# Rotated queries and keys with their two 64-dimension parts exchanged: the sine product whole on DVE, the cosine product in halves on GpSimd

### What does this kernel compute?

```python
def _rotate_half(x):
    d = x.shape[-1] // 2
    return jnp.concatenate([-x[..., d:], x[..., :d]], axis=-1)
...
q = q * cos + _rotate_half(q) * sin
k = k * cos + _rotate_half(k) * sin
...
scores = jnp.einsum('bqhd,bkhd->bhqk', q, k) * scale
...
attn = jax.nn.softmax(scores, axis=-1)
out = jnp.einsum('bhqk,bkhd->bqhd', attn, v).reshape(b, s, NH * HD)
return out @ Wo.T
```

### What does the change do?

The rotated tile is stored with its lower and upper 64 dimensions exchanged, for queries and keys alike. The sine table already has the layout that the unshifted product needs, so the sine product reads and writes the same partitions and is one DVE operation over 128 partitions instead of two over 64. The cosine product now crosses from one half of the partitions to the other and becomes two GpSimd operations over 64 partitions. GpSimd also waits for all its own earlier operations before it, and for its first product before the second.

```diff
@@ GpSimd, the rotation @@
                         pool.wait_ge(proj_taken, now(k, len(ROPES), r + 1))
-                        pool.wait_ge(turn_split, now(k, len(ROPES), r - 1))
-                        nc.gpsimd.tensor_tensor(turned[r % 2][:], taken[r % 2][:], cos[:, pos], ALU.mult).then_inc(cos_made, 1)
-                        pool.wait_ge(cos_made, now(k, len(ROPES), r + 1))
+                        pool.wait_ge(turn_made, made["turn"])
+                        pool.wait_ge(turn_split, made["split"])
+                        if not first:
+                            pool.wait_ge(x_split, made["x"])
+                            pool.wait_ge(w_split, made["w"])
+                            pool.wait_ge(wo_split, made["wo"])
+                        nc.gpsimd.tensor_tensor(turned[r % 2][0:64], taken[r % 2][64:128], cos[64:128, pos], ALU.mult).then_inc(cos_made, 1)
+                        pool.wait_ge(cos_made, 2 * now(k, len(ROPES), r) + 1)
+                        nc.gpsimd.tensor_tensor(turned[r % 2][64:128], taken[r % 2][0:64], cos[0:64, pos], ALU.mult).then_inc(cos_made, 1)
+                        pool.wait_ge(cos_made, 2 * now(k, len(ROPES), r + 1))
+                        made["turn"] += 1
                         pool.wait_ge(sin_made, now(k, len(ROPES), r + 1))
                         nc.gpsimd.tensor_tensor(turned[r % 2][:], turned[r % 2][:], turn_sin[r % 2][:],
                                                 ALU.add).then_inc(turn_made, 1)
@@ VectorE, the sine product @@
                         dve.wait_ge(proj_taken, now(k, len(ROPES), r + 1))
                         dve.wait_ge(turn_made, now(k, len(ROPES), r - 1))
-                        nc.vector.tensor_tensor(turn_sin[r % 2][0:64], taken[r % 2][64:128], sin[64:128, pos], ALU.mult)
-                        nc.vector.tensor_tensor(turn_sin[r % 2][64:128], taken[r % 2][0:64], sin[0:64, pos],
-                                                ALU.mult).then_inc(sin_made, 1)
+                        nc.vector.tensor_tensor(turn_sin[r % 2][:], taken[r % 2][:], sin[:, pos], ALU.mult).then_inc(sin_made, 1)
```

More of the change, by code:

```diff
@@ L303, in _ @@
             pool.sem_inc(wo_split, SPLITS)
-            for s in (cos_made, turn_made, turn_split):
-                pool.sem_inc(s, len(ROPES))
+            pool.sem_inc(cos_made, 2 * len(ROPES))
+            pool.sem_inc(turn_made, len(ROPES))
+            pool.sem_inc(turn_split, len(ROPES))
+            made = {"turn": len(ROPES), "split": len(ROPES)}
+            for name, positions in (("x", SPLIT_X), ("w", SPLIT_W), ("wo", SPLIT_WO)):
+                made[name] = SPLITS + sum(runs(at(positions, n), SPLITS, True, False) for n in range(FIRST, FIRST + STEPS))
             pool.memset(ident[:], 0.0).then_inc(const_step, 1)
@@ L328, in body @@
                         nc.gpsimd.tensor_tensor(lo, turned[r % 2][:], hi.bitcast(F32), ALU.subtract).then_inc(turn_split, 1)
+                        made["split"] += 1
                     use = fill_at(n - 1)
@@ L342, in body @@
                         lower_parts(pool, nc.gpsimd, k, n, first, last)
+                        for name, positions in (("x", SPLIT_X), ("w", SPLIT_W), ("wo", SPLIT_WO)):
+                            made[name] += runs(at(positions, n), SPLITS, first, last)
             run_rounds(pool, body)
```

### Where does the old version spend its time?

One profiled execution on the slowest core, in us unless ns is written; L12 is line 12 of the kernel. 1 busy time (PEld: TensorE's weight loads), 2 busy tenths in 40 slices (PEclk: granted clock), 3 DMA queues, 4 the chain that ended last, 5 costly groups with the idle time before them and its releaser, 6 DMA issues. The chain is left out here.

```text
span 1536.7 us, 27801 instructions
## 1 busy us (share of the span) xinstructions
PE 1285.1 (84%) x8732; PEld 1129.8 (74%) x8732; DVE 1049.6 (68%) x2092; ACT 854.6 (56%) x1875; POOL 705.7 (46%) x718
## 2 busy tenths in 40 slices
PE   4899899899899899899999896123289799999966
PEld 3698798798798798798898796122155799999954
DVE  3777777777777777777777774800012799999956
ACT  3566565655565555665565553500011799999942
POOL 3433534533533534534334310277700688888850
PEclk9999999999999999999999996565579899999989
DMA  6320130110221110322100001042200888888868
GB/s 218 97 71 1 50 122 23 39 63 1 85 87 53 35 37 1 110 63 70 44 1 1 1 1 32 28 103 101 100 0 0 247 260 265 259 259 264 261 206 276
DMA packets 100291, 151.26 MB, mean 98 GB/s; under 512 B 10410, under 2 KB 73038, under 8 KB 100196
## 3 DMA queue, kind: packets, MB, share of 16 engines
q1 hardware_dynamic: 89156, 124.75, 26.9%
q0 software_dynamic: 11040, 25.30, 4.8%
HBM read 92.51 MB, written 62.46 MB: 101 GB/s over the span
## 5 line engine op out<-in xcount | busy, mean ns | idle before, releaser
L484 DVE TENSOR_REDUCE neg_max<-scores 128x1 f32<-128x256 f32 (+7 forms) x256 | 192.8, 754 | 178.7 <-PE scores L596 178.5
L402 ACT ACTIVATE pt_hi<-pt 128x512 fp32r<-128x512 f32 (+3 forms) x384 | 174.8, 490 | 242.3 <-PE pt L605 240.3
L452 DVE TENSOR_TENSOR pt_lo<-pt,pt_hi 128x512 fp32r<-128x512 f32 (+3 forms) x384 | 201.6, 553 | 24.8 <-ACT pt_hi L402 19.1
L524 PE MATMUL o_ps<-pt_hi,v_hi 128*128 128x256 f32 (+1 forms) x640 | 194.9, 304 | 27.1 <-DVE o_lo L460 26.4
L375 ACT ACTIVATE probs<-scores,neg_max 128x256 f32<-128x256 f32 (+7 forms) x256 | 190.1, 743 | 30.3 <-DVE neg_max L484 29.6
L336 POOL TENSOR_TENSOR turned<-taken,cos 128x512 f32<-128x512 f32 x80 | 107.7, 1347 | 169.7 <-ACT taken L385 169.5
L525 PE MATMUL o_ps<-pt_lo,v_hi 128*128 128x256 f32 (+1 forms) x640 | 180.8, 283 | 0.0
L526 PE MATMUL o_ps<-pt_hi,v_lo 128*128 128x256 f32 (+1 forms) x640 | 180.2, 282 | 0.0
L605 PE MATMUL pt<-ident,probs 128*128 128x128 f32 x1152 | 170.0, 275 | 10.2 <-ACT probs L375 7.3
L339 POOL TENSOR_TENSOR turned<-turned,turn_sin 128x512 f32<-128x512 f32 x80 | 102.5, 1282 | 132.1 <-DVE turn_sin L493 132.1
L328 POOL TENSOR_TENSOR q_lo<-turned,q_hi 128x512 fp32r<-128x512 f32 x64 | 82.8, 1294 | 174.5 <-ACT q_hi L412 174.5
(11 more groups left out here) (186 smaller groups left out, 3653.2 us busy)
## 6 DMA issues: line engine op xcount, KB each, us to landing
rows_dram<-empty SPq DMA_DIRECT2D x32, 919.1 KB
up_raw<-in_up SPq DMA_DIRECT2D x69, 368.0 KB
x_in<-rows_dram SPq DMA_DIRECT2D x68, 258.0 KB
parts<-results_dram SPq DMA_DIRECT2D x16, 768.0 KB, 9.9
down_raw<-in_down SPq DMA_DIRECT2D x69, 128.0 KB
down_raw<-in_down_tail SPq DMA_DIRECT2D x69, 112.0 KB
w_raw<-in_w SPq DMA_DIRECT2D x8, 768.0 KB, 7.7
x_raw<-in_xT SPq DMA_DIRECT2D x8, 512.0 KB, 4.7
```

Source lines behind the costliest of these rows:

```text
L402: nc.scalar.activation(pt_hi[m // 2 % 2][:, a:z, P * (m % 2):P * (m % 2) + P], pt_ps[c % 2][:, 0:P * (z - a)].rearrange("p (k q) -> p k q" ...
L452: nc.vector.tensor_tensor(pt_lo[m // 2 % 2][part], pt_ps[c % 2][:, 0:P * (z - a)].rearrange("p (k q) -> p k q", q=P), pt_hi[m // 2 % 2][pa ...
L484: nc.vector.tensor_reduce(neg_max[:, n % 4:n % 4 + 1], scores_ps[n % 2][:, score_cols(n)], AX.X, ALU.max, negate=True).then_inc(max_made, 1)
L524: nc.tensor.matmul(out, lh, rh, start=first, stop=False)
```

### What were the times without the change?

| | |
|---|---|
| time, median of 3 runs | 1539.1 us (1538.41 to 1540.33) |
| profiled execution, its own time | 1538.6 us |
| its span | 1536.7 us |
| PE busy | 1285.1 us (84%) |
| DVE busy | 1049.6 us (68%) |
| ACT busy | 854.6 us (56%) |
| POOL (GpSimd) busy | 705.7 us (46%) |
| 100 to 900 us (800 us of attention): PE / DVE / ACT / POOL busy | 754.9 / 600.6 / 476.6 / 328.1 us |
| TensorE granted clock in these 800 us | 0.98 to 0.99 |

### Faster or slower?

Faster: a run takes 2.2% less time than it did.

The changed kernel took 1507.1 us (median of 8 runs, 1503.5 to 1507.8) against 1540.7 us (8 runs, 1537.8 to 1545.4): a ratio of 0.9776, 95% interval 0.9761 to 0.9791, or 33.6 us faster. The forecast was 1520 us with a range down to 1509. The profiled execution took 1501.6 us, its span 1499.1 us; it is the fastest of this kernel's runs, so the profile shows some 3 us more gain than the medians.

What follows compares the result with a forecast made beforehand. The prediction took TensorE to bound attention; about 18 to 20 us fewer TensorE waits for DVE, with GpSimd's second product hidden, took the kernel from 1540.7 us to 1520 us, range 1509 to 1534 us.

Steps and rivals of the forecast that it cites:

- TensorE bounds attention, and the gain is in its waits for DVE: Attention, 100 to 900 us: TensorE busy 754.9 us, at most some 45 us of idle to win, most of it waiting for DVE.
- 18 to 20 us of TensorE's waits: Whole of attention: some 40 TensorE waits for DVE, mean 0.85 us, each expected to lose 0.5 us.
- the mean of 783 ns: DVE's sine operations before the change were put at 841 and 783 ns; one of the two was to go.
- the granted clock as near full: TensorE in attention, 100 to 900 us: clock taken as near full, with no gain counted for it.
- GpSimd's second product fits into its wait and costs nothing: GpSimd: second cosine product, 1.33 us in each of 80 rotations (106 us), fits into 121.5 us of waits; sum no later.
- the strongest way to a slower kernel: Neighbouring rotations: GpSimd's chain slips, its added time stretches DVE's sine; 1 us lost at 16 places, 1555 us; slower 0.07.
- 0.8 us of DVE time a rotation: DVE: one of two sine operations goes, the other takes about 840 ns; 0.8 us earlier behind 80 rotations, 63 us in all.

### Why was the prediction wrong?

**The main cause of the outcome.** The kernel got 33.6 us faster because DVE's part of each rotation, which stood in front of values that TensorE waits for, got shorter, and because the shorter waits no longer let TensorE's clock drop. In the profile attention ended 38.8 us sooner: TensorE's waits behind DVE fell from 50.7 to 25.4 us (25.2 us), and the time lost to half speed fell from 10.2 us to none. That is 35.4 us; the other 3 us are in TensorE's busy time, which fell by 13.4 us (842.7 to 829.3 us) where the clock accounts for 10.2, and are not explained. With the sine product put back into halves the kernel took 1611.4 us, and 1549.9 us where GpSimd's second cosine product had to wait for it, both above the kernel before, so no other part of the change made it faster by itself. It would have gained more: GpSimd's second cosine product held DVE back, and with that product moved behind the sine product the kernel took 1490.2 us.

**Right: TensorE bounds attention, and the gain is in its waits for DVE.** The forecast expected 18 to 20 us of TensorE's waits to go, from some 40 waits at 0.5 us each. 25 us went. The waits for the head output's low part fell from 26.4 to 14.9 us and those for the residual sum from 14.6 to 4.5 us. The second was undervalued: where a key rotation follows a query rotation in the steps with few key tiles, DVE's second half took 1.68 us in the kernel before, and the forecast counted it with the mean of 783 ns. This is that place, in DVE's timeline of the kernel before:

```profile
388.25 0.95 DVE L492 TENSOR_TENSOR turn_sin<-taken,sin 64x512 f32<-64x512 f32 x1
389.22 1.68 DVE L493 TENSOR_TENSOR turn_sin<-taken,sin 64x512 f32<-64x512 f32 x1
390.93 0.56 DVE L452 TENSOR_TENSOR pt_lo<-pt,pt_hi 128x384 fp32r<-128x384 f32 x1
```

From the start of the sine product to the start of the next operation it is 2.68 us here. At the same place in the changed kernel it is 0.61 us, because the sine product began together with GpSimd's sum and was not the one that was held back:

```profile
374.59 0.69 DVE L508 TENSOR_TENSOR turn_sin<-taken,sin 128x512 f32<-128x512 f32 x1
375.20 0.56 DVE L468 TENSOR_TENSOR pt_lo<-pt,pt_hi 128x384 fp32r<-128x384 f32 x1
...
374.58 1.84 POOL L353 TENSOR_TENSOR turned<-turned,turn_sin 128x512 f32<-128x512 f32 x1
```

Attention has eight such places. In four of them it went so, and TensorE's wait of 1.7 us for the residual sum is gone. In the other four the sine product came a hundredth of a microsecond later against the sum and took 1.83 us, and TensorE still waits 0.9 us. That four fell the right way is luck and no part of the forecast.

**Left out: the clock.** The forecast took the granted clock as near full, since wide windows show 0.98 to 0.99, and gave it no term. The missing 1 to 2% of 800 us is 8 to 16 us, and 10.2 us by the finer windows, which is half of the gain that was forecast. It lay in six dips to 1.2 GHz of 3 to 4 us each, and shortly before each of them TensorE had waited 1.3 or 1.7 us for DVE. Small matmuls put into those waits in the kernel before removed every one of these dips and 9.1 us (ratio 0.9941, 0.9913 to 0.9968) with the late operations of DVE left as they were. This was the step that put the time outside the range: without the 9 us of clock the changed kernel would have taken some 1516 us, inside it (an estimate, 1507.1 + 9.1), and with them in the sum the forecast would have been some 1511 us. The Trainium skill's page "TensorE: Matmul & The Clock Gate" says under "What's actually happening" that the default state is throttled and activity releases it; the dips shortly behind waits, and their absence with filler, fit that.

**Wrong: GpSimd's second product fits into its wait and costs nothing.** It fits into GpSimd's time, as its wait for the sine product fell from 121.5 to 20.1 us between 100 and 900 us. But the two engines don't run beside each other. A sine product that begins during a GpSimd operation ends 0.55 us after the end of that operation; alone it takes 0.69 us. In the changed kernel 75 of 80 were held so, and the mean was 1.20 us. With two operations on each engine they alternate, so both DVE halves are held: 1611.4 us, of which about 60 us came back (1549.9 us) when GpSimd's second product had to wait for the sine product. Moving the same wait in the changed kernel gave 1490.2 us, 13 us less by the ratios, of which 8.8 us show in attention. With one cosine product over all partitions in place of the two, attention ended 12.8 us sooner than in the changed kernel. So the price that was set at nothing was some 9 to 13 us. The sentence of the forecast on the strongest way to a slower kernel did name this stretching, and took it for unlikely.

The Trainium skill's page "SBUF — State Buffer", under "Who interferes with whom", states that a DVE instruction with two SBUF inputs contends with a GpSimd instruction that reads SBUF, and that the order of issue decides who blocks. The trace agrees for the sine and cosine products, which read `taken` and a table from SBUF: the one that began second was held, the sine product up to 1.84 us and the cosine product up to 1.77 us. `pt_lo`, `o_lo`, the residual sum and `neg_max` each read one operand from PSUM, and for them no such stretching was seen: in the changed kernel `pt_lo` over 512 columns took 0.67 to 0.69 us beside GpSimd's products and sums (45 of them) and without (90 of them).

**Wrong in size: 0.8 us of DVE time a rotation.** The forecast gave the one sine product that stays the mean of a half, 0.84 us. By the groups the two halves took 1.62 us and the whole takes 1.19, so 0.43 us; unheld, a half takes 0.68 to 0.69 us and the whole 0.69. A little more comes at the edges: the changed kernel's sine product begins 0.09 us before the row maximum ends (372.27 against 372.36), while before the halves began behind its end (385.58 against 385.54). DVE's busy time fell by 47.3 us, not 63. The smaller saving of DVE time still gave the larger gain, because more of it than forecast fell where TensorE waits.

The outcome is thus three misses of the forecast, two up (waits 5 us, clock 9 us) and one down that the first already contains (GpSimd's hold, 9 to 13 us). Left open: why only some of the equal waits in the kernel before are followed by a dip (attention repeats the two long waits eight times; two of these pairs show two dips, two show one, the other four none), and what makes up the few us of the moved wait's gain outside attention.

### What carries over to other kernels?

Before an operation is moved to GpSimd "because it has time there", lay its timeline over DVE's: if both read two SBUF operands, count not the sum of the durations but who starts beside whom, and order the two with a wait, which can be faster than letting them overlap. A granted clock of 0.98 over a wide stretch is worth cutting into windows of 2 to 4 us: here it hid six half-speed stretches, and with them a quarter of the gain. And a group's mean hides the one place in a period where an operation takes twice as long; that place is often the one that the busiest engine waits for.

### What did the runs show of the hardware?

- A DVE `tensor_tensor` with both inputs in SBUF (0.69 us for 512 fp32 columns) that begins while a GpSimd `tensor_tensor` runs ends 0.54 to 0.60 us after that one's end, whatever part of it was left: durations from 0.67 to 1.84 us. A GpSimd product begun while the sine product ran took 1.46 to 1.77 us instead of 1.28.
- An operation over 64 partitions takes the time of one over 128 at 512 columns: GpSimd's product some 1.28 us for both where nothing holds it, DVE's 0.68 to 0.69 us for both.
- TensorE's clock dropped to its lower level for 3 to 4 us behind some single waits of 1.3 to 1.7 us in an otherwise busy stretch, and not behind others of the same length, at some 1.5 us a dip; 34 small matmuls in each 32 steps kept it up.
